# Row loads of the first eight expert blocks moved from ScalarE to SyncE, between the weights of the lanes

## The edit

SyncE loads the weights of lanes 0 and 1, then waits for the scatters and the zeroed table, loads the rows of blocks 0 and 1, and goes on by pairs: rows of blocks 2 and 3, weights of lanes 2 and 3, rows of blocks 4 and 5, weights of lanes 4 and 5, rows of blocks 6 and 7, and then weights as before. ScalarE keeps the row loads of block 8 and later.

```diff
                 _, at = nc.values_load_multi_w_load_instructions(
                     tabs[0:1, i, q:q + 2, :].rearrange("p q c -> p (q c)"), engines=[mybir.EngineType.SP], min_val=0, max_val=NE * CAP,
                     skip_runtime_bounds_check_because="the table is clamped to the experts and to the rows of the slots")
+                if b >= 2 and b < RING:
+                    first_rows(b, (at[1], at[3]))
                 for u in range(2):
                     if i > 0:
                         sp.wait_ge(S["y_done"], b + u - LANES + 1)
                     sp.dma_start(moe_w[q + u], a["moe"][bass.ds(at[2 * u] % NE, 1), :, :].rearrange("a p n -> p (a n)"),
                                  cond=(at[2 * u] < NE) if i > 0 else None).then_inc(w_loaded[q + u], 16)
+                return at[1], at[3]
+
+            def first_rows(b, at):
+                for u in range(2):
+                    sp.dma_start(xg[:, b + u, :], x_slots[bass.ds(at[u], 128), :]).then_inc(x_loaded[b + u], 16)
             sp.wait_ge(S["tabs_ready"], 1)
-            for b in range(0, NBLK, 2):
+            at = load_pair(0)
+            sp.wait_ge(S["rows_scattered"], 16 * TOPK * NW)
+            sp.wait_ge(S["zero_rows"], 32)
+            first_rows(0, at)
+            for b in range(2, NBLK, 2):
                 load_pair(b)
...
-                if b >= RING:
-                    act.wait_ge(S["extras_ready"], (b - RING) // 2 + 1)
+                act.wait_ge(S["extras_ready"], (b - RING) // 2 + 1)
                 act.dma_start(xg[:, b % RING, :], x_slots[bass.ds(at, 128), :]).then_inc(x_loaded[b % RING], 16)
             act.wait_ge(S["tabs_ready"], 1)
-            act.wait_ge(S["rows_scattered"], 16 * TOPK * NW)
-            act.wait_ge(S["zero_rows"], 32)
-            for b in range(RING):
-                load_rows(b)
             rows_turned(0)
```

## The program it belongs to

```python
def _moe_forward(hidden_states, ...):          # T = 2368 tokens, H = 256, E = 64 experts, K = 6
    x = hidden_states.reshape(-1, H)
    shared = silu(x @ sg_w.T) * (x @ su_w.T) @ sd_w.T
    scores = sigmoid(x @ gate_w.T) + gate_bias
    # keep the 4 best of 8 groups of experts, then the 6 best experts of a token
    topk_w, topk_i = lax.top_k(masked_scores, K)
    topk_w = topk_w / (topk_w.sum(axis=-1, keepdims=True) + 1e-08)
    comb = zeros((T, E)).at[arange(T)[:, None], topk_i].add(topk_w)
    h = silu(einsum('th,eih->eti', x, eg_w)) * einsum('th,eih->eti', x, eu_w)
    routed = einsum('eti,ehi,te->th', h, ed_w, comb)
    return (shared + routed).reshape(B, S, H)
h = h + _moe_forward(_layernorm(h), ...)
```

## Baseline

| what | value |
|---|---|
| time, median of 3 runs | 808.12 us (807.57 to 809.65) |
| the profiled execution's own time; its span | 808.63 us; 806.8 us |
| TensorE (PE) busy in the span | 723.7 us (90%) |
| TensorE busy from 450 to 470 us, granted clock | 13.32 of 20.00 us, 0.66 |
| TensorE busy from 470 to 538 us, granted clock | 68.00 of 68.00 us, 1.00 |
| TensorE busy from 538 to 655 us (five stretches) | 115.52 of 117.00 us |
| TensorE busy from 655 to 717 us, granted clock | 62.00 of 62.00 us, 1.00 |
| first weight load of the experts (L387) issued | 441.38 us |
| first product of the experts (L731) | 458.02 us |

### One profiled run, no edit

How to read it: one execution, slowest core, us unless ns; L and a number is a source line. 1 busy time by engine, 2 the same in 40 slices (tenths; PEclk the granted TensorE clock), 3 DMA queues, 4 the chain that set the end, 5 groups by cost and what they waited for, 6 DMA issues and landing times. The chain is left out here.

```text
span 806.8 us, 16639 instructions
## 1 busy us (share of the span) xinstructions
PE 723.7 (90%) x5214; PEld 633.6 (79%) x5214; DVE 424.9 (53%) x1525; ACT 341.0 (42%) x852; POOL 349.1 (43%) x415
## 2 busy tenths in 40 slices
PE   6997999999989999999941399999999999997775
PEld 4876888888768888888831399999999999996664
DVE  0325566565445677777656144444444444444886
ACT  0001544344434444454420166666666656662000
POOL 1016322121011477777777056666656566662000
PEclk9998999999989999999985599999999999999997
DMA  5889832222100122222223556677766565645883
GB/s 175 259 238 272 225 93 84 88 82 87 45 0 1 41 92 87 90 87 89 92 99 110 175 150 178 215 227 226 227 203 182 163 185 166 177 122 218 282 264 106
DMA packets 77946, 119.00 MB, mean 147 GB/s; under 512 B 13084, under 2 KB 61221, under 8 KB 77862
## 3 DMA queue, kind: packets, MB, share of 16 engines
q1 hardware_dynamic: 32816, 57.05, 23.0%
q10 hardware_dynamic: 31318, 30.68, 14.2%
q0 software_dynamic: 13728, 30.24, 10.5%
HBM read 126.20 MB, written 54.92 MB: 224 GB/s over the span
## 5 line engine op out<-in xcount | busy, mean ns | idle before, releaser
L731 PE MATMUL bank<-W 128*128 128x128 f32 (+13 forms) x4723 | 696.9, 324 | 40.6 <-DVE W L1469 16.5
L731 PEld LDWEIGHTS bank<-W 128*128 128x128 f32 (+8 forms) x4723 | 591.9, 175 | 124.5 <-issue 24.3
L511 POOL DMA_INDIRECT y_tok<-W x174 | 169.1, 972 | 120.2 <-issue 79.4
L488 POOL DMA_INDIRECT x_slots<-W x114 | 114.7, 1006 | 42.8 <-issue 31.8
L1432 DVE TENSOR_TENSOR W<-bank,W 128x128 f32<-128x128 f32 x174 | 50.8, 292 | 145.4 <-ACT W L683 143.4
L691 ACT ACTIVATE W<-bank,W 128x256 f32<-128x256 f32 x174 | 82.6, 475 | 91.4 <-PE bank L731 71.0
L1018 PE MATMUL bank<-W 128*128 128x128 f32 x348 | 67.5, 276 | 15.0 <-DMA W<-x_slots 15.0
L677 ACT ACTIVATE W<-bank 128x256 f32<-128x256 f32 x174 | 66.8, 385 | 32.6 <-issue 32.3
L1018 PEld LDWEIGHTS bank<-W 128*128 128x128 f32 x348 | 44.0, 142 | 15.8 <-issue 15.2
L1152 DVE TENSOR_TENSOR W<-bank,W 111x444 f32<-111x444 f32 x88 | 48.4, 612 | 12.4 <-PE bank L731 12.4
L620 ACT ACTIVATE W<-bank,W 114x256 f32<-114x256 f32 (+3 forms) x60 | 27.4, 458 | 60.3 <-PE bank L731 60.2
(11 more groups left out here) (152 smaller groups left out, 498.8 us busy)
## 6 DMA issues: line engine op xcount, KB each, us to landing
W<-in_moe SPq DMA_DIRECT2D x174, 384.0 KB
W<-x_slots ACTq DMA_DIRECT2D x174, 137.0 KB
W<-y_tok SPq DMA_DIRECT2D x18, 768.0 KB, 5.7
x_slots<-W SPq DMA_DIRECT2D x1, 8768.0 KB, 35.5
W<-in_patches SPq DMA_DIRECT2D x20, 333.0 KB, 6.7
y_tok<-W POOLq DMA_INDIRECT x174
x_rows<-W SPq DMA_DIRECT2D x22, 111.0 KB
h_rows<-W SPq DMA_DIRECT2D x22, 111.0 KB
```

The lines of the kernel that those rows point to most:

```text
L488: pool.indirect_dma_start(x_slots, bass.IndirectOffsetOnAxis(ap=slot_i[0:n, t, k:k + 1], axis=0), x[0:n, t, :], None, bounds_check=NE * CA ...
L511: pool.indirect_dma_start(y_tok, bass.IndirectOffsetOnAxis(ap=idx_y[:, b // 2 % EXTRA, b % 2:b % 2 + 1], axis=0), ys[b % YRING], None, bou ...
L731: return pe.matmul(out_, lhsT, rhs, start=start, stop=stop)
```

## A guess before measuring

It took TensorE, busy throughout the expert stage, as the bound, so the first block's start decides: 3.7 + 3.1 + 0.3 - 0.3 = 6.8 us, 808.1 - 6.8 = 801.3 us, range 799.5 to 804.3.

## Timing with the edit

The edit saved 0.85% of the run time.

The kernel after takes 800.93 us (median of six runs, 799.63 to 802.93) against 807.85 us before (six runs, 806.87 to 809.65): 6.92 us less, ratio 0.9915 with a 95% interval of 0.9897 to 0.9933. The profiled execution took 800.33 us, its span is 798.5 us.

A forecast was written before the change was run, and what follows sets the result against it.

The forecast's parts named there:

- The blocks end as early as they begin: Expert stage, about 470 to 717 us: TensorE busy in practically every microsecond, so the stage ends as early as it begins.
- The scatters land sooner: Before the first row load: with four lanes' weights held back, last scatter lands near 447 us, not just before 451; 3.7 us.
- SyncE's registers being loaded ahead of the wait: At the wait for the scatters: SyncE has its registers loaded before it, a gain of 0.3 us.
- 350 GB/s for the held weights: DMA from 442.5 to 449.4 us: at roughly this rate the held 1.57 MB took 4.5 us.
- The copy no longer stands behind the loads: ScalarE's copy of the first turned rows: with SyncE issuing row loads, at about 454.4 instead of 457.50 us; 3.1 us.
- The held weights do no harm: Blocks 2 to 5: held weights share the DMA with 1.1 MB of rows; only 0.3 us allowed for waits.
- 2.7 MB at 350 GB/s: DMA at the start of the blocks: held weights and rows together 2.7 MB, put at some 7 us.
- The way to slower: Blocks 2 to 7: SyncE's slower sequence starves them, TensorE pauses, half clock lasts longer; over 10 us, 811 us; slower 0.03.
- Nothing behind takes it back: Behind the start of the experts: nothing there takes back the 6.8 us gained.

## Afterwards

### Why the prediction was right, and where its sizes were off

The prediction was 801.3 us, the kernel took 800.93. The main cause of the gain is that the first expert block starts 7.88 us sooner after the last scatter (6.08 us instead of 13.96), for two reasons that the runs separate. With the row loads on SyncE alone the kernel was 4.53 us faster (ratio 0.9950, 0.9931 to 0.9969), with the weights of lanes 2 to 5 held back alone 3.55 us (0.9959, 0.9936 to 0.9981); the product of the two ratios is 0.9909, and the whole change measured 0.9915, so within the noise they add up. In the traces the first product came 3.91 us and 3.56 us sooner after the last scatter with either half, 7.47 together.

That the time came within 0.4 us of the forecast is in part luck. The forecast's terms made 6.8 us, the first block started 7.88 us sooner, and the medians gained 6.92 (5.4 to 8.3 by the interval of the ratio). Whether 1 us is really lost behind the start, these runs can't tell.

**The blocks end as early as they begin.** The prediction took TensorE as the limit of the whole expert stage, so that a sooner start moves its end by as much. It held: from the first product to the shared expert's first down products it was 279.36 us before and 279.33 after. Inside, two small things about cancel. TensorE ran at 1.2 GHz for about 6 us from its first product before and about 4 us after (granted clock 0.54 from 458 to 464 us, and 0.52 from 448 to 452 us, 1.00 behind either), worth about 1 us by an estimate from these numbers; and one wait of 1.11 us for an expert's weights, at 568 us, stands only in the trace after. With either half of the change alone that stretch was shorter still (granted clock 0.60 and 0.58 over 3.3 us, 1.00 behind) and there was no such wait, so this part took 278.32 us with the row loads on SyncE alone and 277.92 with the weights held back alone.

**The scatters land sooner.** The prediction put 3.7 us on it, and 0.3 us on SyncE's registers being loaded ahead of the wait: 4.0 together. This is the term that was mis-sized: from the last scatter's start to the first row load it fell from 7.37 to 2.62 us, so 4.75. Before, ScalarE went on 6.73 us after the last scatter's start and issued 0.64 us later, as it first loaded a register; after, the scatter landed in 2.45 us and SyncE issued 0.17 us later. So the landing gained up to 4.28 us and the registers about 0.5. The prediction had taken the landing at 2.9 us, above the 2.6 of the median scatter. (Its 350 GB/s for the held weights is a little high too: the five slices average 325 GB/s, and 1.57 MB are then 4.8 us and not 4.5.) That the weights were the reason is shown: with only their place changed the wait fell to 3.43 us, and with only the row loads moved it stayed at 6.50.

**The copy no longer stands behind the loads.** Predicted 3.1 us, measured 3.02 (from the turn's start to the copy 3.78 before, 0.76 after). With the row loads on SyncE alone it was 0.75. That one other order on the same engine is not enough is shown too: with ScalarE loading two blocks' rows, copying, and then loading the other six, the first product came 3.84 us sooner, the blocks took 3.86 us longer, and the time stayed at 809.23 against 809.37 us. An order that spreads the six loads over the later blocks was not run, so these runs do not show that another engine is needed. The Trainium skill says in "DMA: Bandwidth & Descriptors", section "Issuing engines are not separate DMA queues", that DMAs from several engines run on the same 16 DMA engines, and that issuing from another engine saves only the sequencer's time to initiate them, which is usually small beside the DMA. The traces fit the first part: TensorE had the first rows 2.29 us after their issue from ScalarE and 2.27 from SyncE. On the size this case is no usual one: a row load took 0.75 us of ScalarE, a third of those 2.29 us, and eight in a row, 6.02 us, held up the copy behind them.

**The held weights do no harm.** The prediction allowed 0.3 us for waits in blocks 2 to 5. There was none there. (Its 2.7 MB at 350 GB/s would be 7.7 us, not some 7.) The likely reason is SyncE's order, each pair's rows ahead of its weights: in the kernel after the first rows were on TensorE 2.17 us after their issue, but with the weights held and ScalarE still issuing the rows, the first held load went out 0.18 us ahead of the first rows and the others between the row loads; the first rows took 3.53 us to TensorE, and block 1's landed after 5.61. So part of what the change gives seems to be that its two halves keep out of each other's way; no run changed that order on SyncE alone.

**The way to slower** (TensorE pausing at every pair of the first blocks and staying longer at half clock, 811 us) did not come about: no wait for rows or weights stands in the trace between the first product and 568 us.

**Nothing behind takes it back.** This holds for the blocks. In the profiled execution the part behind them took 1.69 us more, a group of 24 matmuls running 7.14 us at a granted clock of 0.77 instead of 5.46 us at 1.00, after a pause of 2.12 us where the kernel before had paused 2.14. Both kernels with half of the change show the same 7.14 us, and the kernel before and the one with only the order on ScalarE changed show 5.46. The pause does not tell them apart. Whether the change brings this on, by when it lets the group start, or whether it is chance in three profiles of five, is open; no run was made for it.

The prelude, up to the start of the last scatter, is the same code in all five profiles and ended between 441.98 and 445.96 us. The spans of two single profiles can therefore differ by up to 4 us in a part that the change doesn't touch, and the 8.3 us between the spans here are not its worth; that is the medians' 6.92 us, and the 7.88 us by which the first block starts sooner.

### What to carry to other kernels

When a stage is full once it runs, look at what lies between the last event of the stage before and its first instruction, and at what each engine does in program order there: a queue of loads on an engine that also computes delays the compute by the time of all of them, and moving the compute ahead of some of them can only move the delay, as it did here (3.84 us sooner, then 3.86 us longer). Prefetches that nobody needs yet should not be issued in front of the last transfers that everybody waits for; issue them in the order in which the data is needed, also among themselves.

### What the runs showed of the hardware that was not expected

The issue of a load did not get shorter with fewer bytes. Here are the issue times of the row loads on SyncE in the kernel after (by line: engine, instruction, count, shortest/median/longest ns, first and last start)

```profile
L395 SPq DMA_DIRECT2D W<-x_slots x8: 332/333/333, 444.6 to 451.5; - x8
```

and of the weight loads on SyncE in the kernel before, the first six and then all:

```profile
L387 SPq DMA_DIRECT2D W<-in_moe x6: 332/354/423, 441.4 to 444.9; - x6
...
L387 SPq DMA_DIRECT2D W<-in_moe x174: 73/73/423, 441.4 to 723.8; - x174
```

The issue of 137 KB of rows took 333 ns, that of 384 KB of weights 332 to 423 ns. The median of 73 ns over all 174 is no price of a weight load: behind the first six, the kernel loads only when a lane's expert changes (the `cond` in the diff), and 140 of the 174 took 73 to 99 ns while the other 34, the first six among them, took 332 ns or more. From 470 to 717 us SyncE's queue moved 11.01 MB, which is 28 loads of 384 KB; that is 34 with the first six.

On ScalarE eight row loads took 6.02 us; in the chain of the kernel before, a row load is 0.34 to 0.37 us of issue and 0.28 us of loading the register with its address, with shorter steps between. On SyncE, with the registers loaded ahead for six of the eight and the weights of all lanes still in front, they took 4.28 us. And in that kernel, with six lanes' weights in flight, the last scatter landed after 6.34 us, where it took 2.45 us with two lanes' weights.
